# A resampler's first head: the halo's scores read earlier on VectorE, and the projection jobs of its steps in another order

## The diff under test

In step 1 the query job changes places with the first of the two value jobs, VectorE reads the halo's scores directly behind the read of step 1's own scores rather than at the end of the step, and in steps 2 and 3 no job stands ahead of the turns: the first stands behind the scores, the other two at the end.

```diff
@@ -259,7 +259,7 @@
             if n == 0:
                 v = vals(0, 0, R_BLK)
-                MAKES += [k[0:2] + v[0:2], k[2:4] + v[2:4], v[4:7], v[7:10]]
+                MAKES += [k[0:2] + v[0:2], k[2:3] + v[2:3] + k[3:4] + v[3:4], v[4:7], v[7:10]]
                 continue
@@ -282,6 +282,8 @@
             js = [ORDER.index(j) for j in MAKES[w]] if w < STEPS else []
+            if w in (2, 3):
+                return [], js[0:1], js[1:]
             return js[0:1], js[1:2], js[2:]
@@ -714,6 +716,10 @@
                     dve.tensor_scalar(p[:, w % NP, 0:3 * SN].rearrange("p (b c) -> p b c", c=SN), scores, -R_SCALE, R_BIG, ALU.mult, ALU.min,
                                       accum_out=nmx[:, w % 2:w % 2 + 1]).then_inc(s_read, 1)
+                if w == 1:
+                    dve.wait_ge(hs_done, 1)
+                    dve.tensor_scalar(ph[:, 0:3 * SN].rearrange("p (b c) -> p b c", c=SN), h_scores, -R_SCALE, R_BIG, ALU.mult, ALU.min,
+                                      accum_out=hmx[:, :]).then_inc(hs_read, 1)
                 for m in middle:
                     job(m)
@@ -725,10 +731,6 @@
-                if w == 1:
-                    dve.wait_ge(hs_done, 1)
-                    dve.tensor_scalar(ph[:, 0:3 * SN].rearrange("p (b c) -> p b c", c=SN), h_scores, -R_SCALE, R_BIG, ALU.mult, ALU.min,
-                                      accum_out=hmx[:, :]).then_inc(hs_read, 1)
```

## The computation

```python
kv_input = jnp.concatenate([xn, ln], axis=1)      # 154 media rows + 1024 token rows
kv = kv_input @ Wkv + bkv
k, v = jnp.split(kv, 2, axis=-1)
q, k, v = (to_heads(q), to_heads(k), to_heads(v)) # 8 heads of 128
q = q * DH ** (-0.5)
attn = jax.nn.softmax(jnp.einsum('bhid,bhjd->bhij', q, k), axis=-1)
out = jnp.einsum('bhij,bhjd->bhid', attn, v)
return out.transpose(0, 2, 1, 3).reshape(b, -1, INNER) @ Wo + bo
```

## Where the time went without the edit

| what | value |
|---|---|
| time, median of 3 runs | 506.36 us (505.58 to 508.72) |
| the profiled execution's own time | 506.37 us |
| its span, slowest core | 504.6 us (cores 499.8 to 504.6) |
| TensorE (PE) busy | 468.4 us, 93% |
| VectorE (DVE) busy | 336.7 us, 67% |
| ScalarE (ACT) busy | 287.4 us, 57% |
| score reads of the 32 steps, DVE line 715 | 44.4 us, mean 1386 ns |
| score reads of the 32 steps, first and last start | 33.2 us and 251.8 us |

### Its profile

The page is one execution under the profiler, slowest core; times in us unless marked ns, Lnnn a source line. Parts: engine busy times, 40 slices in busy tenths (PEclk is TensorE's granted clock), DMA queues, the critical chain, the costliest instruction groups (busy, mean ns, idle before and its releaser), DMA issues. The chain is left out here.

```text
span 504.6 us, 9318 instructions; the slowest of 8 cores (499.8 to 504.6 us)
## 1 busy us (share of the span) xinstructions
PE 468.4 (93%) x3524; PEld 435.9 (86%) x3524; DVE 336.7 (67%) x746; ACT 287.4 (57%) x574; POOL 132.1 (26%) x235
## 2 busy tenths in 40 slices
PE   6998899999999999999996989999999988898775
PEld 6596898999999999999995879999999977676663
DVE  2844777777677767778867642443765568768796
ACT  2642663555554555555533855754667847775583
POOL 0513102031111202001102464943894302000010
PEclk9799999999999999999997989999999999999999
DMA  6610042101000100000004523589565100000001
GB/s 184 196 42 2 1 136 84 31 2 53 1 31 2 32 2 1 10 1 12 3 0 122 220 84 95 168 262 244 164 174 184 64 0 2 2 1 1 1 2 42
DMA packets 13411, 33.54 MB, mean 66 GB/s; under 512 B 1821, under 2 KB 5367, under 8 KB 11703
## 3 DMA queue, kind: packets, MB, share of 16 engines
q1 hardware_dynamic: 12951, 32.56, 20.9%
q10 hardware_dynamic: 416, 0.39, 0.3%
HBM read 32.28 MB, written 0.66 MB: 65 GB/s over the span
## 5 line engine op out<-in xcount | busy, mean ns | idle before, releaser
L441 POOL COPY x_p<-x_p 128x26 f32<-128x26 f32 x64 | 11.1, 205 | 178.1 <-ACT x_p L534 178.1
L506 ACT ACTIVATE x_pth<-x_ps 128x512 fp32r<-128x512 f32 (+1 forms) x96 | 46.9, 527 | 17.6 <-PE x_ps L860 17.1
L659 DVE TENSOR_TENSOR x_ptl<-x_ps,x_pth 128x512 fp32r<-128x512 f32 (+1 forms) x96 | 50.2, 551 | 9.3 <-ACT x_pth L506 8.8
L1324 DVE TENSOR_TENSOR moe_gl<-moe_ps,moe_gh 128x514 fp32r<-128x514 f32 x40 | 27.6, 693 | 34.9 <-ACT moe_gh L1244 34.9
L1373 PE MATMUL moe_ps<-moe_xh,moe_wh 128*128 128x258 f32 x160 | 46.7, 292 | 4.4 <-DVE moe_gl L1324 2.8
L860 PE MATMUL x_ps<-all_ident,x_p 128*128 128x128 f32 x320 | 45.8, 274 | 1.4 <-DVE all_wraw L730 1.1
L715 DVE TENSOR_SCALAR_CACHE_REDUCE x_p<-x_ps 128x1182 f32<-128x1182 f32 x32 | 44.4, 1386 | 3.8 <-PE x_ps L872 2.3
L1373 PE MATMUL moe_ps<-moe_xl,moe_wh 128*128 128x258 f32 x160 | 45.7, 286 | 0.0
L1373 PE MATMUL moe_ps<-moe_xh,moe_wl 128*128 128x258 f32 x160 | 45.6, 285 | 0.0
L1389 PE MATMUL moe_ps<-moe_gl,moe_wh 128*128 128x256 f32 (+1 forms) x160 | 45.5, 284 | 0.0
L1389 PE MATMUL moe_ps<-moe_gh,moe_wh 128*128 128x256 f32 (+1 forms) x160 | 45.4, 284 | 0.1
(11 more groups left out here) (413 smaller groups left out, 1445.9 us busy)
## 6 DMA issues: line engine op xcount, KB each, us to landing
moe_gate<-moe_cw_rows SPq DMA_DIRECT2D x64, 128.5 KB, 5.3
all_wraw<-in_wmoe SPq DMA_DIRECT2D x5, 1024.0 KB, 6.5
moe_raw<-in_wmoe SPq DMA_DIRECT2D x5, 1024.0 KB, 6.1
x_early<-in_wf SPq DMA_DIRECT2D x1, 2048.0 KB, 14.7
x_raw_kq<-in_wkq SPq DMA_DIRECT2D x7, 256.0 KB, 2.9
x_early<-in_xc SPq DMA_DIRECT2D x1, 1562.0 KB, 11.1
all_wraw<-in_wq SPq DMA_DIRECT2D x1, 1024.0 KB, 11.6
x_raw_v<-in_wv SPq DMA_DIRECT2D x4, 256.0 KB, 4.7
```

What stands on the lines that cost most here:

```text
L506: act.activation(turn_dst(pth, x, lo, hi), turn_src(x, g), ACT.Copy).then_inc(hi_done, 1)
L659: last = dve.tensor_tensor(turn_dst(ptl, x, lo, mid), turn_src(x, g)[:, 0:mid - lo, :], turn_dst(pth, x, lo, mid).bitcast(F32), ALU.subtract)
L1324: dve.tensor_tensor(halves(gl[:, u % 2, :]), hid(u), halves(gh[:, u % 2, :]).bitcast(F32), ALU.subtract).then_inc(g_split, 1)
```

## Expected

TensorE was taken to bound the kernel where the change acts; 3.2 us of waits saved less 1.7 of new waits gave 1.5 net, 506.4 - 1.5 = 504.9 us, range 503.0 to 506.8.

## On the chip

Change in run time: -0.43%.

Over 20 runs beside the kernel before the median is 505.31 us, against 507.4 us. The medians are of all runs; the ratio leaves out the slow ones, in which a die ran at a lower clock. The ratio is 0.9957 (95% interval 0.9939 to 0.9975): of 506.4 us that is 2.2 us less, between 1.3 and 3.1. The profiled execution took 503.95 us (506.37 before), its slowest core 502.2 us (504.6).

What follows compares the result with a forecast made beforehand.

Steps and rivals of the forecast that it cites:

- what is gained by step 4 is kept: Behind step 4 TensorE is nearly without gaps up to 252 us, so gains there last to the end.
- The halo's read was worth 1.1 us: Before the first turn: halo scores read directly behind step 1's scores, out at about 45.8 us, saving 1.1 us.
- 0.9 for the query's low part: Step 1: with a value job ahead of the query, the job that waited 0.9 us finds its bank free.
- 1.2 for value jobs' low parts: Steps 1 to 3: some 1.2 us of the five value waits lie there, including 0.31 at 62.13, counted as saved.
- at most 3.2: Upper bound in us on TensorE waits saved in steps 1 to 3: halo's read, query's and value jobs' low parts.
- Two new waits near 1 us: Steps 2 and 3: last job waits for the first value job's low part, queued behind VectorE's score read; near 1 us each.
- their sum of 1.7 us: Cost of the new waits in steps 2 and 3 together, less what is overlapped: 1.7 us.
- The way to the other side: VectorE's and ScalarE's queues limit steps 2 and 3; each new wait grows to 2.2 us against 3.2 saved: 507.6 us.

## Review

### Why the forecast held, and where it missed

**Main cause.** The kernel is faster because VectorE reads the halo's scores as soon as they are there. Before, they were complete at 44.40 us, but VectorE, whose program had the low parts of a query and two value jobs ahead of the read, began it at 49.16, and TensorE's first turn needs the banks they lie in. With that read moved up and nothing else changed, the stretch from step 1's score read to step 31's ("the stage" below) is 1.82 us shorter on all eight cores and the time 0.994 (0.9906 to 0.9974) of before; the full change shortens the stage by 1.85 us, and the reordered jobs with the read left late lengthen it by 0.46.

**The forecast as a whole:** 1.5 us faster, 504.9 us, as 3.2 saved less 1.7 for new waits. The stage gave 1.85 us, the ratio 2.2 (1.3 to 3.1), which is 504.2 us. The 0.35 us between the last two is within the interval, and nothing is made of it.

**That what is gained by step 4 is kept held.** On the cores whose TensorE kept its clock the kernel leads by 1.89 us at step 4's score read (24.85 against 22.96 us behind step 1's), by 1.84 at step 5's and by 1.85 at step 31's.

**The halo's read was worth 1.1 us: mis-sized.** Alone it is worth 1.82. Here a row's idle time understates what the wait cost. A value job's matmuls start 0.12 us apart but each row lasts 0.28, and the idle time counts only from the row's modelled end. Ahead of the first turn it reads 1.13 us, while the starts lie 1.41 apart (49.27 to 50.68), so 1.29 us were lost. The other 0.5 us came from a wait that was counted on its own: with the turns sooner, VectorE reaches the next low part sooner, and a value job's 0.70 us wait falls to 0.19.

**Waits of 1.1 us for the halo's read, 0.9 for the query's low part and 1.2 for value jobs' low parts as separate gains, "at most 3.2" in all: the bound was too low, and the step by step account failed.** In the full change all of these waits are gone, as forecast, but they gave more than 3.2: ahead of the first turn alone 2.9 us were saved, and by my estimate from the distances of starts, with the 0.1 us by which the first matmul behind a wait is longer, about 4.3 by step 4's first turn. With some 2.5 us for the new waits, below, that gives the lead of 1.8 us which the kernel has there. Nor are they independent. With the halo's read moved up and nothing else, 0.5 us of the value job's 0.70 us wait went too. Swapping the query with a value job brought 0.37 us on top of that, not 0.9, since a later job waits 1.00 us for the same query's low part when steps 2 and 3 keep a job ahead of the turns. The 0.31 us wait at the first job of step 4 stayed at 0.32 in both kernels that moved the read and kept those places; it went only with them, and the exchange lost.

**Two new waits near 1 us, in steps 2 and 3: held; their sum of 1.7 us was too small.** They measured 1.03 and 1.00 us of idle time, and lost 1.19 and 1.16 by the distance of starts. The place and the cause were as said: the low part of the first value job behind VectorE's 1.39 us score read. With the longer first matmul behind each wait the price is about 2.5 us. So the gains were some 1.1 us too small and the price some 0.8, and that 1.5 came near the stage's 1.85 is in part luck.

**What the forecast did not ask is whether each part is worth its price.** The third part, no job ahead of the turns in steps 2 and 3, has a net value of -0.34 us: without it and with the other two the stage is 2.19 us shorter than before, on all eight cores (one execution; its time of 505.4 us is a single run). What it does is trade a 1.00 us wait in step 2 and short ones for two of 1 us each. On two of the eight cores of the full change TensorE's clock also fell behind those waits, and the stage took 210.39 us, almost what it took before (210.64); that the waits bring the fall is not shown.

**The way to the other side did not come,** that VectorE's and ScalarE's queues become the limit at 2.2 us for each new wait. But the two waits could not be had back by this other order of VectorE's program either: with the low part taken ahead of the score read both 1 us waits vanished, 2.9 us of others came, and the stage was 0.9 us longer than with the change as it is. Whether VectorE's work or ScalarE's copies set the pace in those steps stays open.

### What to carry to other kernels

When an engine's reader holds back another engine's next stage, move the read up in the reader's own program before moving jobs about: this one reordering of VectorE gave 1.82 us by itself, where the whole change gave 1.85. Measure a change's parts separately, by the distance between two instructions of the traces that all cores reproduce to 0.1 us rather than by the total; that showed that the third part of a winning change, no job ahead of the turns in steps 2 and 3, cost 0.34 us. Cost a wait by the distance of starts less the usual distance, and follow the reader's queue behind it before adding up waits as if each could be had by itself.

### What the runs showed of the hardware

TensorE's granted clock fell to half, for some 3 us, on some cores behind the new waits. In the kernel after, core 7's clock in the stretches of step 3's end and step 4 (PEclk is the third figure from the end):

```profile
core 7: us, PE busy (x) PEld busy (x) DVE busy (x) ACT busy (x) POOL busy (x), PEclk, DMA share, GB/s
52.00:56.00 4.00, 4.00 (x32) 4.00 (x31) 3.46 (x7) 2.31 (x8) 1.76 (x6) 1.00 0.01 2
56.00:58.00 2.00, 1.02 (x9) 0.82 (x7) 1.71 (x5) 1.14 (x2) 0.00 (x0) 1.00 0.00 0
58.00:59.70 1.70, 1.57 (x16) 1.32 (x15) 1.03 (x3) 1.08 (x5) 0.34 (x2) 1.00 0.00 0
59.70:63.20 3.50, 3.50 (x16) 3.39 (x15) 1.53 (x5) 1.79 (x3) 0.00 (x0) 0.52 0.51 123
```

At 59.7 us it goes from the 2.4 to the 1.2 GHz level. The same eight turns take 1.91 us on core 7 and 1.04 on core 4, and the stage ends 1.6 us later (210.39 against 208.8). Ahead of the fall TensorE had stood for 1.03 us up to 51.2 us and for 0.97 up to 57.3, and then ran six matmuls of a value job and ten of 8 columns. The fall came on 2 of 8 cores in the kernel after and on 2 of 8 (in step 4) with the jobs reordered and the halo's read left late. With the first value job's low part taken ahead of the score read, where 1.7 us of waiting comes right before step 4's first job, it came on 6 of 8, three on each die. It came in steps 2 to 5 on none of the 24 cores of the three kernels that keep a job ahead of the turns in steps 2 and 3. Yet these have waits of the same size, only earlier: up to 1.13 us before the change, 0.86 with the halo's read moved alone, 1.00 with the query's swap besides. In the kernel with the jobs reordered and the read left late two cores also lost clock in step 2, behind the 2.7 us wait, one of them again in step 4. That the waits near step 3's end bring the fall is what these counts suggest; no run isolated it, and why one core falls and its neighbour does not stays open.

The Trainium skill, "TensorE: Matmul & The Clock Gate", section "A second HAM failure mode: psum-queue depth-cycling", says of a bf16 kernel that frequent short idle spells between groups of matmuls, as banks are cycled, make the clock swing between half and full. The traces here agree so far as that no wait in the kernel after was over 1.03 us of idle time in these steps, and TensorE fell to about half clock on 2 of 8 cores (0.52 over the stretch above). But each fell only once in these steps, and the 1.13 us wait before the change was followed by no fall on any core.
